# Cross attention with normalised heads: one stage in place of four, and DMA transposes in place of matmul transposes

## The diff under test

The stages become one. Queries and keys are projected tile by tile; ScalarE copies and squares each, VectorE reduces it, and the roots are taken in two parts, the first for the first batch of 256 tokens. The terms now have eight slots of 8 channels (the product of the two third terms is dropped), so a head has 64 rows and two heads fill 128. They are made in sixteen quarters (a batch's token tile and half of the heads), the queries' on VectorE and the keys' on GpSimd, and each quarter is turned by a DMA transpose. The scores have four PSUM buffers in place of three. The layer norm is done at the end of the same stage, in halves, by a helper that other sublayers use already.

```diff
-def L1_xattn(g, W):
+def L1_xattn(g, W, weights):
     nc = g.nc
+    G = B * 8
+    wq, wk, wv = W("wq", 2), W("wk", 2), W("wv", 2)
     with ExitStack() as ctx:
         sb, pb = places(g, ctx)
-        q, k = sb("q", [P, NT, 256]), sb("k", [P, NT, 256])
-        v = sb("v", [P, NT, 32, 9])
-        jobs = token_jobs(g, g.XT, W("wq", 2), 2, 256, lambda t, c, n: put(g, q[:, t, :]))
...
-        sc = [pb(f"bc_s{i}", [P, 2, S]) for i in range(3)]
+        sc = [pb(f"bc_s{i}", [P, 512]) for i in range(4)]
...
-        w = [sb(f"bc_w{i}", [P, 2, S]) for i in range(8)]
-        parts = [[sb(f"bc_{n}_parts{i}", [P, 64, SLOTS, 8], BF16) for n in "qk"] for i in range(2)]
-        rest = [sb(f"bc_rest{i}", [P, 64, 8]) for i in range(3)]
-        qs = [sb(f"bc_qs{i}", [KR, 4, S], BF16) for i in range(2)]
-        ks = [sb(f"bc_ks{i}", [KR, 4, S], BF16) for i in range(2)]
...
+        x = [sb(f"bc_x{i}", [P, 256]) for i in range(2 * NT)]
+        sqr = [sb(f"bc_sq{i}", [P, 256]) for i in range(6)]
+        rs = sb("bc_rs", [P, 2 * NT, 32])
+        kr, qr = sb("bc_kr", [P, 16, 8]), sb("bc_qr", [P, 16, 8])
+        kst, qst = ([sb(f"bc_{n}{i}", [P, 16, 8, 8], BF16) for i in range(4)] for n in ("kst", "qst"))
+        kT, qT = ([sb(f"bc_{n}{i}", [P, 2, 16, P], BF16) for i in range(2)] for n in ("kT", "qT"))
+        v = sb("bc_v", [P, NT, 32, 9])
+        w = [sb(f"bc_w{i}", [P, 512]) for i in range(8)]
...
+        quarters = [(b, c, t) for b in range(B) for c in range(2) for t in range(2)]
...
+            def item(n):
+                t, keys = 2 * (n // 4) + n % 4 // 2, n % 2 == 0
+                return t, keys
+            def terms(e, link, b, c, t, keys):
+                n = 4 * b + 2 * t + (0 if keys else 1)
+                dst, r = (kst, kr) if keys else (qst, qr)
+                dst = dst[2 * c + t]
+                heads = x[n][:, 128 * c:128 * c + 128].rearrange("p (h d) -> p h d", d=8)
+                slots = [slice(a, 8, 3) if keys else slice(3 * a, min(3 * a + 3, 8)) for a in range(3)]
+                firsts = slice(1, 7, 3) if keys else slice(3, 5)
+                spread = lambda a, m: a.unsqueeze(2).to_broadcast([P, 16, m, 8])
+                if b >= 1:
+                    e.wait_ge(landed[c][(b - 1) % 2], 64 * ((b - 1) // 2 + 1))
+                link(e.tensor_tensor(heads, heads, bcast(rs[:, n, 16 * c:16 * c + 16], 8), ALU.mult))
+                link(e.tensor_copy(dst[:, :, slots[0], :], spread(heads, 3)))
+                link(e.tensor_tensor(r[:], heads, dst[:, :, 0, :], ALU.subtract))
+                link(e.tensor_copy(dst[:, :, slots[1], :], spread(r[:], 3)))
+                e.tensor_tensor(dst[:, :, slots[2], :], spread(r[:], 2), dst[:, :, firsts, :],
+                                ALU.subtract).then_inc(kmade if keys else qmade, 1)
+            def project(n):
+                t, keys = item(n)
+                if n >= 4:
+                    nc.tensor.wait_ge(copied, n - 3)
+                    nc.tensor.wait_ge(squared, n - 3)
+                for k in range(2):
+                    last = nc.tensor.matmul(sc[n % 4][:, 0:256], (g.CT if keys else g.XT)[:, k, t * P:t * P + P],
+                                            (wk if keys else wq)[:, k, :], start=(k == 0), stop=(k == 1))
+                last.then_inc(projected, 1)
+            def project_values(t):
+                if t >= 1:
+                    nc.tensor.wait_ge(v_stored, t)
+                for k in range(2):
+                    last = nc.tensor.matmul(pv[:, :], g.CT[:, k, t * P:t * P + P], wv[:, k, :], start=(k == 0), stop=(k == 1))
+                last.then_inc(v_ready, 1)
             def scores(i, h):
-                if h == 0:
-                    nc.tensor.wait_ge(stored_q, i + 1)
-                    nc.tensor.wait_ge(stored_k, i + 1)
-                n = 4 * i + h
-                if n >= 3:
-                    nc.tensor.wait_ge(exped, n - 2)
+                b, c, p, n = i // 8, i % 8 // 4, 2 * (i % 8) + h // 2, 4 * i + h
+                if n == 0:
+                    nc.tensor.wait_ge(copied, 2 * NT)
+                    nc.tensor.wait_ge(squared, 2 * NT)
+                if h == 0 and i % 4 == 0:
+                    nc.tensor.wait_ge(landed[c][b % 2], 64 * (b // 2 + 1))
+                if n >= 4:
+                    nc.tensor.wait_ge(exped, n - 3)
+                e = slice(64 * (h % 2), 64 * (h % 2) + 64)
                 for kt in range(2):
-                    last = nc.tensor.matmul(sc[n % 3][:, kt, :], ks[i % 2][:, h, kt * P:kt * P + P],
-                                            qs[i % 2][:, h, :], start=True, stop=True)
+                    last = nc.tensor.matmul(sc[n % 4][:, kt * S:kt * S + S], kT[b % 2][e, kt, p, :], qT[b % 2][e, :, p, :],
+                                            start=True, stop=True)
                 last.then_inc(scored, 1)
...
-                wait_parts(0)
-                turn_queries(0)
-                turn_keys(0)
+                for n in range(2 * NT):
+                    project(n)
+                project_values(0)
+                project_values(1)
                 for i in range(G + 2):
                     for h in range(4):
                         if i < G:
                             scores(i, h)
-                        if h == 0 and i + 1 < G:
-                            wait_parts(i + 1)
-                            turn_queries(i + 1)
-                        if h == 1 and i + 1 < G:
-                            turn_keys(i + 1)
+                        if h == 1 and i + 2 < NT:
+                            project_values(i + 2)
                         if h == 2 and 1 <= i <= G:
                             outputs(i - 1)
                         if h == 3 and i >= 2:
                             out_turns(i - 2)
-            def store_keys(i, copy):
-                nc_wait = nc.vector if i % 2 == 0 else nc.scalar
-                nc_wait.wait_ge(turned_k, i + 1)
-                if i >= 2:
-                    nc_wait.wait_ge(scored, 4 * (i - 1))
-                copy(ks[i % 2][:], pk[:]).then_inc(stored_k, 1)
+                fin.turn(0)
+                fin.turn(1)
             @block.scalar
...
+                def take(n):
+                    act.wait_ge(projected, n + 1)
+                    nc.scalar.copy(x[n][:, :], sc[n % 4][:, 0:256]).then_inc(copied, 1)
+                    if n >= 6:
+                        act.wait_ge(reduced, n - 5)
+                    nc.scalar.activation(sqr[n % 6][:, :], sc[n % 4][:, 0:256], ACT.Square).then_inc(squared, 1)
+                def root_of(part, k):
+                    act.wait_ge(mean, k)
+                    nc.scalar.activation(rs[:, part, :], rs[:, part, :], ACT.Sqrt).then_inc(root, 1)
+                for n in range(2 * NT):
+                    take(n)
+                    if n == 4:
+                        root_of(slice(0, 4), 1)
+                root_of(slice(4, 2 * NT), 2)
+                for n in range(4 * G):
+                    act.wait_ge(scored, n + 1)
+                    if n >= 8 and n % 4 == 0:
+                        act.wait_ge(used, n // 4 - 1)
+                    nc.scalar.activation(w[n % 8][:, :], sc[n % 4][:, :], ACT.Exp, scale=8 ** -0.5).then_inc(exped, 1)
+                fin.root(0)
+                fin.store(0)
+                fin.root(1)
+                fin.store(1)
+            @block.gpsimd
+            def _(pool):
+                link = Count(pool, kchain)
+                nc.gpsimd.memset(v[:, :, :, 8:9], 1.0).then_inc(ones_made, 1)
+                for b, c, t in quarters:
+                    pool.wait_ge(inverse, 1 if b == 0 else 2)
+                    terms(nc.gpsimd, link, b, c, t, True)
+            @block.sync
+            def _(sp):
+                for i, (b, c, t) in enumerate(quarters):
+                    if b >= 2 and i % 4 == 0:
+                        sp.wait_ge(scored, 32 * (b - 1))
+                    for made, dst, src in ((qmade, qT, qst), (kmade, kT, kst)):
+                        sp.wait_ge(made, i + 1)
+                        sp.dma_start(dst[b % 2][:, t, 8 * c:8 * c + 8, :], src[2 * c + t][:].rearrange("p h s d -> p (h s d)"),
+                                     transpose=True).then_inc(landed[c][b % 2], 16)
+                for c in range(2):
+                    for b in range(2):
+                        sp.wait_ge(landed[c][b], 128)
+                if weights is not None:
+                    sp.wait_ge(g.weights_in, weights)
...
-                link = Count(dve, chain_dve)
+                link = Count(dve, qchain)
+                def reduce(n):
+                    dve.wait_ge(squared, n + 1)
+                    nc.vector.tensor_reduce(rs[:, n, :], sqr[n % 6][:, :].rearrange("p (h d) -> p h d", d=8), AX.X,
+                                            ALU.add).then_inc(reduced, 1)
+                def mean_of(part, count):
+                    dve.wait_ge(reduced, count)
```

(142 more changed lines are left out.)

24 lines of the change are left out of this document (removed).

## What the kernel has to compute

```python
def _rmsnorm(t):
    return t * jax.lax.rsqrt(jnp.mean(t * t, axis=-1, keepdims=True) + EPS)
q = x @ Wq.T
k_raw = context @ Wk.T
v_raw = context @ Wv.T
q = q.reshape(b, n, 32, 8).transpose(0, 2, 1, 3)
kv = jnp.concatenate([k_raw, v_raw], axis=-1)
kv = kv.reshape(b, m, 32, 8, 2)
k = kv[..., 0].transpose(0, 2, 1, 3)
v = kv[..., 1].transpose(0, 2, 1, 3)
q = _rmsnorm(q)
k = _rmsnorm(k)
scores = jnp.einsum('bhnd,bhmd->bhnm', q, k) * 8 ** -0.5
attn = jax.nn.softmax(scores, axis=-1)
out = jnp.einsum('bhnm,bhmd->bhnd', attn, v)
out = out.transpose(0, 2, 1, 3).reshape(b, n, 256)
...
x = _layernorm(x + out, axis=-1)
```

## Where the time went without the edit

| what | us |
|---|---|
| median of 3 runs | 2043.39 |
| profiled execution, its own time | 2044.2 |
| its span | 2042.2 |
| first store of a projected query tile | at 985.6 |
| first square of the normalisation | at 1006.8 |
| first stacking of terms | at 1026.5 |
| first and last exponential | at 1044.6 and 1144.3 |
| layer norm, first operation | at 1151.7 |
| next sublayer, first matmul | at 1160.6 |

### Profiler output for the unedited kernel

One profiled execution on the slowest core, in us unless ns is written; L12 is line 12 of the kernel. 1 busy time (PEld: TensorE's weight loads), 2 busy tenths in 40 slices (PEclk: granted clock), 3 DMA queues, 4 the chain that ended last, 5 costly groups with the idle time before them and its releaser, 6 DMA issues. The chain is left out here.

```text
span 2042.2 us, 28328 instructions
## 1 busy us (share of the span) xinstructions
PE 1663.7 (81%) x9541; PEld 1041.5 (51%) x9541; DVE 1330.9 (65%) x2650; ACT 1052.0 (52%) x2070; POOL 605.5 (30%) x499
## 2 busy tenths in 40 slices
PE   7967899999997897999559799864999777358924
PEld 3743466666776535666446567452222434217712
DVE  3766877676764347885477556348999657924467
ACT  2013556555643147985248467325998522415525
POOL 0405342232200008994041050004980000407610
PEclk9979999999999998999879799887555668688959
DMA  4000000000000101110000000007999600020000
GB/s 203 27 1 26 1 1 1 1 1 1 1 1 0 59 22 42 49 45 11 16 1 2 27 1 2 24 32 193 183 184 185 119 5 5 0 83 1 1 0 21
DMA packets 163006, 80.64 MB, mean 39 GB/s; under 512 B 155280, under 2 KB 156432, under 8 KB 161200
## 3 DMA queue, kind: packets, MB, share of 16 engines
q1 hardware_dynamic: 162720, 78.46, 15.9%
q10 hardware_dynamic: 144, 0.39, 0.0%
HBM read 39.44 MB, written 1.11 MB: 20 GB/s over the span
## 5 line engine op out<-in xcount | busy, mean ns | idle before, releaser
L1213 POOL TENSOR_TENSOR ss_u<-dx,b_rows 128x512 f32<-128x512 f32 x128 | 159.1, 1277 | 242.3 <-POOLq L181 226.3
L2094 ACT ACTIVATE qc_p<-qc_s,qc_bias,sq 128x1024 int16<-128x1024 f32 x128 | 154.0, 1203 | 16.9 <-DVE qc_bias L2060 6.6
L1295 DVE TENSOR_TENSOR_SCAN ss_h<-ss_decay,ss_u 128x512 f32<-128x512 f32 x128 | 146.5, 1203 | 24.4 <-PE ss_ht L1253 18.5
L932 ACT ACTIVATE gq_p<-gq_s,gq_bias,gq_rq 128x512 f32<-128x512 f32 x128 | 98.4, 773 | 119.0 <-DVE gq_bias L1002 118.9
L2058 DVE TENSOR_REDUCE qc_mx<-qc_s 128x1 f32<-128x1024 f32 x128 | 155.4, 1214 | 4.8 <-PE qc_s L1993 4.8
L865 POOL TENSOR_TENSOR gq_xw<-gq_x,weights 128x512 f32<-128x512 f32 x48 | 67.9, 1414 | 297.2 <-ACT gq_x L892 296.5
L1993 PE MATMUL qc_s<-kT,qT 64*128 64x512 bf16 x256 | 130.8, 618 | 14.4 <-ACT qc_p L2094 7.1
L1267 PE MATMUL ss_acc<-ss_hc,consts 128*128 128x512 f32 x256 | 131.0, 594 | 0.0
L800 PE MATMUL gq_s<-gq_KT,gq_QT 128*128 128x512 f32 x256 | 121.4, 597 | 3.6 <-ACT gq_p L932 3.6
L822 PE MATMUL gq_o<-gq_pT,gq_V 128*128 128x256 f32 x512 | 121.2, 379 | 1.4 <-DVE gq_pT L1036 1.4
L999 DVE TENSOR_REDUCE gq_mx<-gq_s 128x1 f32<-128x512 f32 x128 | 88.2, 691 | 43.6 <-PE gq_s L800 43.1
(11 more groups left out here) (579 smaller groups left out, 4078.5 us busy)
## 6 DMA issues: line engine op xcount, KB each, us to landing
b_rows<-b_rows SPq DMA_DIRECT2D x16, 512.0 KB, 3.6
weights<-in_weights SPq DMA_DIRECT2D x1, 6152.0 KB, 17.5
weights<-in_weights SPq DMA_DIRECT2D x1, 5248.0 KB, 16.7
weights<-in_weights SPq DMA_DIRECT2D x1, 3072.0 KB, 10.8
weights<-in_weights SPq DMA_DIRECT2D x1, 2156.0 KB, 7.5
qc_pT<-qc_p SPq DMA_TRANSPOSE x128, 3.3
weights<-in_weights SPq DMA_DIRECT2D x1, 1410.0 KB, 9.1
weights<-in_weights SPq DMA_DIRECT2D x1, 1282.0 KB, 5.5
```

The costliest lines, as they stand in the source:

```text
L932: nc.scalar.activation(pr[c % 2][:, t, :], sc[t][:, :], ACT.Exp, bias=bias[:, c, t:t + 1], scale=rq[b % 2][:, t, u:u + 1], accum_out=sm[:, ...
L1213: nc.gpsimd.tensor_tensor(u_in[i % 3][:, :], dx[:, m, hf * HT:hf * HT + HT], rows.rows[c % 2][:, n % rows.NEACH, :], ALU.mult).then_inc(in ...
L1295: nc.vector.tensor_tensor_scan(h[group % 2][:, m, :], decay[i % 2][:].rearrange("p b t -> p (b t)"), u_in[i % 3][:, :], 0.0, ALU.mult, ALU ...
L2094: nc.scalar.activation(pi[i % R][:, :], sc[i % 3][:, :], ACT.Exp, bias=bias[:, i:i + 1], scale=sq[:, t, h:h + 1], accum_out=sm[:, i:i + 1] ...
```

## Forecast, written ahead of the run

In the groups ScalarE's four exponentials were to bound, with VectorE close behind. Savings of 33 us in the start, 18 in the groups and 4 in the tail sum to 55, giving 1988 us, 1972 to 2006 in 8 of 10 cases.

## On the chip

The kernel now needs 2.3% less time.

The changed kernel takes 1996.28 us, the median of 4 runs (1995.11 to 2000.01), against 2042.46 us of the kernel before (4 runs, 2038.28 to 2047.3): a ratio of 0.9768, with a 95% interval of 0.9753 to 0.9783, that is 44 to 50 us saved. The profiled execution took 2000.01 us, with a span of 1998.1 us.

A forecast was written before the change was run, and what follows sets the result against it.

The forecast's parts named there:

- The start, said to save 33 us: Sublayer up to its first exponential: 59 us before, first exponential 26 us into the new stage, so 33 us saved.
- The groups, forecast at 2.55 us each: The 32 groups between start and tail: 2.55 us each in place of 3.1, 82 us in all, 18 us saved.
- the floor put under a group: In the groups, ScalarE's four exponentials bound once transposes leave TensorE: 4 x 598 ns, 2.4 us a group.
- an allowance for VectorE: In the groups, VectorE's terms come close to ScalarE's 2.4 us, so 2.55 us a group was taken.
- The rival, VectorE as the pace of the groups at 2076 us: VectorE's group work stretched beside GpSimd from 2.4 to 5.3 us, groups 170 us, kernel about 2076 us; slower: chance 0.03.
- The tail, said to save 4 us: Behind the last exponential: half the layer norm moves ahead and a barrier goes, about 4 of 16 us saved.

## Review

### Why the prediction was right, and where two of its errors met

The forecast was 1988 us, 1972 to 2006, from a sum of 55 us: 33 in the start (up to the first exponential of the sublayer), 18 in its 32 groups of four heads, 4 in the tail behind the last exponential. Measured were 1996.3 us and, in the trace of the sublayer, 49.3 us: 32.7, 16.1 and 0.5.

**The main cause.** The largest single part of the 46 us comes from taking the turning of the stacked terms off TensorE, and with it the copies from PSUM: 20 us in one pair of kernels, 32 in another. With the start in its old separate stages and the turning on TensorE (two heads on 128 rows, terms in quarters, three score buffers), the 32 groups took 96.6 us and the kernel 2025.2 us. With DMA transposes in their place and the bank that this frees as a fourth score buffer, the groups took 73.5 us and the kernel 2004.9: 20 of the 46 us. The fourth buffer alone is some 5 of the 23 us of the groups: taken from the changed kernel it lengthened the groups from 84.2 to 89.1 us. The other 18 are the turning with its copies, by subtraction across the two pairs of kernels; 256 transposes kept TensorE busy for 22 us there, and what ScalarE's copies cost by themselves was not tried. When the turning was put back into the changed kernel, with one bank for queries and keys and the copies at the head of VectorE's round, it cost 32 us (2027.9 us).

**What the rest is.** The kernel with separate stages and turning on TensorE already saved 17 us against the kernel before (2042.4 to 2025.2), 14 of them in the trace of the sublayer: 9 in the start, where the first scores wait for two quarters of terms and not for a whole batch, 4 in the groups, which have half the transposes with two heads on 128 rows, and 1 in the tail. These parts were not run one by one. The merging of the stages, the most visible part of the change, gave the last 9 (2004.9 to 1996.3; 13.6 in the trace of the sublayer, and the difference stays open). With the turning on TensorE the merged kernel was no faster than the separate stages (2027.9 against 2025.2 us), though the two differ in banks and order of copies too; so the parts do not simply add up.

**The start, said to save 33 us: right in size, and a third of it was given back.** The prediction saw that the second value projection waits for a value store behind VectorE's terms and a long reciprocal, and put the first exponential 26 us behind the first store of a projected tile; it came 26.3 us behind it, with TensorE waiting 9.87 us for that store. What the sum left out is that six of the eight value projections had moved from the start to between the scores. With these six projections left out the groups took 74.0 us in place of 84.2, and the kernel 1982.5 us. Against the changed kernel with its start put back into separate stages, merging shortened the start by 25 us (52.3 to 27.4) and lengthened the groups by 11 (73.5 to 84.2). The wait has a second price: TensorE was busy 2.58 of the 7 us from 1005 to 1012 us, its granted clock there was 0.50, the lower of its two levels (1.2 GHz), and the four matmuls of a value projection took 2.08 us at 1009.42 us against 1.13 us at 1028.94, where the clock was 1.00. The kernel without the six projections had this too (0.51 from 1006 to 1011 us), so it is no part of the 10 us.

**Nor was that wait worth what it showed.** With the two value stores issued earlier the first exponential came 8.7 us earlier, and the groups took 7.5 us longer; the kernel took 1995.0 us. The wait sat in a chain on VectorE (terms, reciprocal, value stores) that the first groups need as well: ScalarE now paused 2.73 and 3.26 us among them, so the order within the chain gained next to nothing.

**The groups, forecast at 2.55 us each: 2.63 measured, by two errors that met.** That the two numbers are close is luck. The step that failed is the floor put under a group: four exponentials at the 598 ns of a single one, 2.4 us of ScalarE, plus an allowance for VectorE. Where the scores lie ready the exponentials overlap: seven took 3.53 us (the kernel with separate stages, at 1030.65 us), so each further one adds 489 ns, and four need less than 2.0 us. The Trainium skill states in "ScalarE: Activation LUTs", section "What ACT_TABLE_LOAD costs", that back-to-back activations overlap by about 93 ns; here it is 109 ns, from the two numbers before. A steady group took 2.2 us (48 exponentials in 26.43 us), which is less than the forecast and more than ScalarE needs. The starts of its exponentials lie 494, 477, 549 and 690 ns apart, so ScalarE waits some 0.25 us a group, and TensorE shows no pause, 25.00 of 25 us. So with the turning gone ScalarE does not bind by its own rate; whether TensorE's work or the handing over of score buffers sets the 2.2 us is not shown (with three buffers it was 2.36). Against this gain of some 11 us stood the first groups, 27 exponentials in 25.9 us where steady groups would take 15, which the forecast did not have.

**The rival, VectorE as the pace of the groups at 2076 us, did not come.** The fear was that all of VectorE's work would be stretched beside GpSimd as one subtraction was before, 1.53 us for 0.69. Single operations did vary (the subtraction for a query term took 0.29 to 0.65 us), but from 1038 us on VectorE was busy 39.28 of 58 us, ScalarE 53.22 and TensorE 55.61. It does stop the groups now and then: ScalarE's longest pause in them, 3.11 us up to 1035.44 us, follows a quarter of terms on VectorE, behind which TensorE waited 2.51 us for a division.

**The tail, said to save 4 us: 0.5.** Half of the layer norm was to move ahead. It did not, since its root waits for ScalarE to finish all exponentials; so VectorE normalises the first half (1.38 us) after the last exponential, in front of the division of the last two groups. The table load of 1.28 us now lies beside other work, but the end of the stage is 1.7 us longer: 3.00 us pass between ScalarE's last copy and its next instruction, against 1.29 before.

**Transposing DMAs against transposes.** Where TensorE turned a quarter (separate stages), eight 128x128 blocks took it 0.62 us and VectorE 0.69 us for the copy; in the changed kernel the DMA took 3.2 to 3.3 us in the median to land a quarter (3.1 to 4.8), and the queue 1.23 to 1.47 us to issue it, once 2.10. The Trainium skill orders them alike ("VectorE: DVE Perf Modes", section "The three transpose paths": for a 128x128 bf16 block 390 ns on TensorE, ending in PSUM, and 1309 ns on the DMA, ending in SBUF). The slower way gains here because the terms are made a batch ahead: past the start no wait of TensorE for a transposing DMA shows in the changed kernel's trace. GpSimd does wait for them, 25.6 us in all, before it writes new terms into the same tiles, and ends its last terms at 1067 us all the same.

### What to carry to other kernels

Where TensorE is full and ScalarE has a lower floor, layout work is worth moving off TensorE even to a slower path (here 3.3 us a quarter against 0.62 and a copy of 0.69), provided that its input is made early; and count the PSUM banks and copies that go with it. When stages are merged, price what the merged start leaves for later: here 11 of the 25 us were lost again between the scores. Price a chain of instructions by how it runs with its input ready, not by the time of one alone. And a long wait in front of a loop is worth only what the loop does not wait for again; try the order before believing the wait.

### What the runs showed of the hardware

- Exponentials of 128x512 from PSUM took 598 ns alone; with the scores ready seven took 3.53 us, 489 ns for each further one. A floor worked out from the time of a single one was 22% too high. The row of 48 that looks unbroken in the timeline, 551 ns each, holds waits.
- The end of a stage grew with its semaphores, each cleared on GpSimd one after another: ScalarE stood idle between its last copy and its next instruction for 1.29 us behind the layer norm's stage with 5 semaphores, 2.19 and 2.36 us behind stages with 26, 2.64 us behind one with 33 and 3.00 us behind the merged one with 35. That the clearing is the cause was not tried by itself.
- The wait of VectorE's copies for the transposes was 28.0 us in all where they stood at the head of a round and queries and keys shared a bank, and 4.1 us where they stood at its end, with a bank each and the start in separate stages. Turning on TensorE cost 31.6 us in the first kernel and 20.3 in the second; which of the differences did it was not taken apart.
